# The low parts of the feed-forward's activations on VectorE, ahead of a step's second weight chunk

## What was changed

VectorE makes both low parts of a step's hid, each as soon as ScalarE's high part is there; GpSimd no longer does. Only the first chunk of a step stays between the halves; the second moves, on ScalarE behind the high copies and on VectorE behind the low parts.

```diff
@@ ScalarE, in ffn(s), after silu of half c
-                        for f in chunks[c:c + 1]:
-                            pair_values(f)
-                            if f + 1 < CHUNKS:
-                                pack(f + 1)
+                        if c == 0:
+                            for f in chunks[:1]:
+                                pair_values(f)
+                                if f + 1 < CHUNKS:
+                                    pack(f + 1)
...
                     for c in range(2):
                         act.wait_ge(hid_ready, 2 * s + c + 1)
                         copy(hid[s % 2][:, HI, c, :], hid_f[:, c, :]).then_inc(hid_hi, 1)
-                    for f in chunks[2:]:
+                    for f in chunks[1:]:
                         pair_values(f)
@@ VectorE, in ffn(s), after the product of half c
-                        for f in chunks[c:c + 1]:
-                            if f + 1 < CHUNKS:
-                                take_bits(f + 1)
-                            merge(f)
+                        if c == 0:
+                            for f in chunks[:1]:
+                                if f + 1 < CHUNKS:
+                                    take_bits(f + 1)
+                                merge(f)
...
-                    for f in chunks[2:]:
+                    for c in range(2):
+                        dve.wait_ge(hid_hi, 2 * s + c + 1)
+                        low(hid[s % 2][:, LO, c, :], hid_f[:, c, :], hid[s % 2][:, HI, c, :]).then_inc(hid_lo, 1)
+                    for f in chunks[1:]:
                         if f + 1 < CHUNKS:
                             take_bits(f + 1)
                         merge(f)
@@ GpSimd
             for s in range(FFN_STEPS):
-                for c in range(2):
-                    pool.wait_ge(hid_hi, 2 * s + c + 1)
-                    tensor(hid[s % 2][:, LO, c, :], hid_f[:, c, :], f32(hid[s % 2][:, HI, c, :]), ALU.subtract).then_inc(hid_lo, 1)
                 for f in ffn_chunks(s):
                     scale(f)
```

## The program it belongs to

```python
x = L0_attn_x                                     # 8 x 256 tokens, 512 wide
x = _layernorm(x + _L0_attn_ref(x, wq, wk, wv, wo))   # 32 query heads, 8 key heads, window 64
# feed-forward: 512 -> 1792 -> 512
Wg = dequant_nf4(gate_q, gate_absmax, (M, HD))    # NF4_CODE[q] * absmax of its block
Wu = dequant_nf4(up_q, up_absmax, (M, HD))
Wd = dequant_nf4(down_q, down_absmax, (HD, M))
g = jnp.einsum('bsh,mh->bsm', x, Wg)
u = jnp.einsum('bsh,mh->bsm', x, Wu)
h = jax.nn.silu(g) * u
x = _layernorm(x + jnp.einsum('bsm,hm->bsh', h, Wd))
```

## The kernel as it stood

| | |
|---|---|
| median of 3 runs | 1641.27 us (1639.09 to 1648.14) |
| profiled execution, its own time | 1642.42 us |
| its span | 1640.4 us |
| busy in the span: TensorE, VectorE, ScalarE, GpSimd | 96%, 72%, 61%, 62% |
| feed-forward matmuls in the span | from 1155.9 to 1627.7 us |
| granted TensorE clock, mean | 0.991 |

### Profiler output for the unedited kernel

One profiled execution on the slowest core, in us unless ns is written; L12 is line 12 of the kernel. 1 busy time (PEld: TensorE's weight loads), 2 busy tenths in 40 slices (PEclk: granted clock), 3 DMA queues, 4 the chain that ended last, 5 costly groups with the idle time before them and its releaser, 6 DMA issues.

```text
span 1640.4 us, 25775 instructions
## 1 busy us (share of the span) xinstructions
PE 1574.4 (96%) x7792; PEld 1320.6 (81%) x7792; DVE 1178.3 (72%) x2731; ACT 1004.6 (61%) x2952; POOL 1017.8 (62%) x1038
## 2 busy tenths in 40 slices
PE   8988999999999999999999999999999999999996
PEld 6877887888888887878888888787887778788885
DVE  5524887888777788877888888787866667667435
ACT  5436777777776776767777777665545445454212
POOL 1347786877776787767877778573254545546314
PEclk9999999999999999999999999999999999999998
DMA  8976555555646655765656555463133242442302
GB/s 293 314 273 215 170 174 156 167 162 153 185 148 203 194 158 163 224 198 149 188 148 178 148 181 156 144 196 115 49 128 125 94 141 78 142 141 90 108 1 103
DMA packets 174169, 260.51 MB, mean 159 GB/s; under 512 B 15568, under 2 KB 132432, under 8 KB 174032
## 3 DMA queue, kind: packets, MB, share of 16 engines
q1 hardware_dynamic: 174032, 258.86, 50.3%
HBM read 169.67 MB, written 89.13 MB: 158 GB/s over the span
## 4 chain that ended last, share of the span: by engine, by line
PE 61%; DVE 12%; ACT 8%; POOL 6%; issue 5%; DMA 5%; SPq 1%; ACTq 0%; DVEq 0%; POOLq 0%
PE ps L665 17%; PE ps L726 14%; PE ps L802 10%; PE ps L821 5%; PE ps L713 4%; PE ps L640 4%; DVE pair_value_mid L1157 3%; PE ps L680 3%; ACT pair_value_late L917 3%; DMA code_sb_late<-codes 2%; PE ps L700 2%; ACT pair_value_mid L917 2%; POOL hid L1381 2%; DVE probs L1172 1%; PE ps L682 1%
## 5 line engine op out<-in xcount | busy, mean ns | idle before, releaser
L665 PE MATMUL ps<-xc,wc 128*128 128x512 f32 x1680 | 438.2, 399 | 30.2 <-DVE c_sb L1087 18.4
L665 PEld LDWEIGHTS ps<-xc,wc 128*128 128x128 f32 x1680 | 306.1, 189 | 96.8 <-issue 33.6
L726 PE MATMUL ps<-wo_parts,o_parts 128*128 128x512 f32 x1536 | 375.4, 393 | 7.2 <-issue 7.1
L726 PEld LDWEIGHTS ps<-wo_parts,o_parts 128*128 128x128 f32 x1536 | 289.0, 189 | 71.6 <-issue 9.8
L802 PE MATMUL ps<-x_parts,ffn_w 128*128 128x512 f32 x1344 | 309.6, 389 | 0.0
L802 PEld LDWEIGHTS ps<-x_parts,ffn_w 128*128 128x128 f32 x1344 | 252.1, 188 | 52.3
L948 ACT ACTIVATE probs<-probs,neg_max 128x128 f32<-128x128 f32 x512 | 198.7, 392 | 101.7 <-DVE neg_max L1177 101.7
L1381 POOL TENSOR_TENSOR hid<-hid_f,hid 128x512 fp32r<-128x512 f32 x56 | 102.0, 1841 | 252.5 <-ACT hid L832 252.5
L1381 POOL TENSOR_TENSOR wo_parts<-wo_raw,wo_parts 128x512 fp32r<-128x512 f32 x64 | 94.4, 1475 | 166.5 <-ACT wo_parts L832 166.5
L1087 DVE TENSOR_TENSOR acc<-ps,acc 128x512 f32<-128x512 f32 x240 | 158.0, 679 | 47.3 <-PE ps L726 39.2
L1381 POOL TENSOR_TENSOR q_parts<-qk_raw,q_parts 128x512 fp32r<-128x512 f32 x128 | 177.1, 1389 | 17.1 <-ACT q_parts L832 16.6
(11 more groups left out here) (81 smaller groups left out, 2621.2 us busy)
## 6 DMA issues: line engine op xcount, KB each, us to landing
qk_scr<-c_sb SPq DMA_DIRECT2D x160, 256.0 KB, 3.2
qk_raw<-qk_scr SPq DMA_DIRECT2D x64, 640.0 KB, 4.5
v_parts<-v_scr SPq DMA_DIRECT2D x192, 128.0 KB, 2.9
ffn_w<-ffn_parts SPq DMA_DIRECT2D x21, 1024.0 KB, 8.5
w_raw<-w_units SPq DMA_DIRECT2D x40, 512.0 KB, 5.0
v_scr<-v_stage SPq DMA_DIRECT2D x32, 512.0 KB, 4.8
wo_raw<-w_o SPq DMA_DIRECT2D x64, 256.0 KB, 3.8
ffn_parts<-w_split_late SPq DMA_DIRECT2D x49, 256.0 KB, 2.8
```

The source lines that it names most:

```text
L665: mm = nc.tensor.matmul(to, wc[:, slot, s, k, :], xc[:, slot, m, k, :], start=(slot in (0, 1, 3) and k == 0 and n == 0), stop=(k == 1 and ...
L726: mm = nc.tensor.matmul(Y, o_half(n, tt)[:, s, h, :], wo_parts[:, (HQ * gq + h) % WO_RING, m, :], start=(h == 0 and k == 0), stop=(h == HQ ...
```

## Measured

The kernel now needs 0.81% less time.

The changed kernel takes 1629.9 us, the median of 6 runs (1625.93 to 1633.33), against 1641.59 us for the kernel before in 6 runs on the same chip. The ratio is 0.9919 with a 95% interval of 0.9898 to 0.9941: faster by 0.8%, 11.7 us by the medians. The profiled execution is the fastest of the six (1625.93 us, span 1624.1), so its own distance to the profile of before is larger, 16.3 us of span.

The account below looks back on a forecast made before the run. TensorE was taken to bound the feed-forward, with some 17 us of idle time as the most to win; 10 to 13 us would remain, a gain of about 4 us, giving 1637 us, range 1628 to 1649 us.

Parts of the forecast that it names:

- TensorE sets the end, nearly alone, and some 17 us is the most that can be won: Feed-forward: 28 TensorE steps of 16.32 us set the end; its idle waits, 7.2, 2.5 and 7.7 us, cap the gain.
- 10 to 13 us of idle time in place of 17: Feed-forward: TensorE idle time expected to remain, VectorE's additions still causing small waits; a gain of about 4 us.
- a loop of VectorE and ScalarE of 15.8 us: Feed-forward step with two chunks: 14.25 us of VectorE and ScalarE work plus about 1.5 us allowed, just under a step.
- win back only half a microsecond: Steps following one with three chunks (5 of 22, about 3.8 us more, overrunning) recover only half a microsecond each.
- the merges, 3.39 us for a chunk: VectorE's three merges of a chunk, at 1.13 us each, counted twice in the loop of a two-chunk step.
- the allowance: In the two-chunk loop: about 1.5 us for the copy, the packing and the semaphores.
- The low part at 0.68 us: VectorE's price per low-part subtraction, taken from its additions of the same shape: 1.4 us more a step, about 38 us in all.
- ScalarE's pair values wait less for their buffers: Feed-forward: GpSimd can scale chunks once merged, not behind a waiting low part, so ScalarE waits less; no size given.
- The strongest way to a slower kernel: Feed-forward loop longer than a step, 16.8 us on the mean; late VectorE additions cost TensorE about 10 us: 1651 us; slower 0.20.

## Looking back

### Why the prediction named the right side and too small a gain

The forecast was 1637 us, a gain of about 4 us, with the most likely outcome (0.56) a time within 0.5% of before. The measured 1629.9 us is a gain of 11.7 us, nearly three times as much. It lies in the stated range of 1628 to 1649 us, but 1.9 us from its fast end, and the working behind the forecast does not lead there.

The main cause of the 11.7 us is a place in GpSimd's queue. Before, GpSimd had to wait for ScalarE's high copies and make two low parts (4.0 us beside VectorE's merges) in each step before it could scale the step's chunks. Until then ScalarE could not refill the pair buffers: it waited 79.0 us for w_split. Its waits for codes were long too, 33.9 us. VectorE's merges and, behind them, its additions came late by that, and TensorE stood idle. Moving only the scaling of a step's first chunk ahead of the low parts, with the engines and the order of before, took 1630.36 us (ratio 0.9939, 0.9915 to 0.9963) and cut the 79.0 us to 1.1. Putting the waits and two subtractions of the same size back ahead of the scaling, with the low parts on VectorE, cost all of the gain and more: 1657.78 us, with 72.4 us of that wait.

Point by point:

- "TensorE sets the end, nearly alone, and some 17 us is the most that can be won" held. TensorE was idle for 7.2 + 2.5 + 7.7 us of waits before the down matmuls, and none of it is left. In the stretch from the first feed-forward matmul to the last that came to 11.1 us (471.65 to 460.53). Of these, 7.1 us had been gaps between matmuls (471.65 less 464.50 busy) and 4.0 us matmuls that took longer (464.50 against 460.53 busy), the longest down matmul 628 ns against 389 now; the waits of weight loads run partly beside waits of matmuls or other matmuls (at 1214.7 us of the trace before, one of each for the same step), so the 17.4 us of the sum are more than was lost, and the ceiling in this stretch was 11.1 us.
- The step that failed is the sum that left "10 to 13 us of idle time in place of 17". It rested on a loop of VectorE and ScalarE of 15.8 us for a step with two chunks, which would win back only half a microsecond in a step of 16.32 us. The changed kernel's timeline has a step where this loop is not held back by TensorE (the lines below): from the product at 1245.82 us to the end of the additions at 1255.25 are 9.4 us, and with a product (0.68), a bit expansion (0.42) and the first chunk's merges (2.6) the loop is 13.1 us. A step can win back about 3 us, so the steps with three chunks are absorbed. The step ahead of this one has three: its additions end 9.4 us after TensorE's start on the next step's matmuls (1242.48 and 1233.12), and those of the step shown 5.8 us after it (1255.25 and 1249.44), so 3.6 us were won back at once, where the sum allowed half a microsecond.

```profile
1240.01 2.47 DVE L1088 TENSOR_TENSOR acc<-ps,acc 128x512 f32<-128x512 f32 x4
...
1245.82 0.68 DVE L1325 TENSOR_TENSOR hid_f<-ps,silu_g 128x512 f32<-128x512 f32 x1
1246.42 2.02 DVE L1085 TENSOR_TENSOR hid<-hid_f,hid 128x512 fp32r<-128x512 f32 x2
1249.96 0.43 DVE L1144 TENSOR_TENSOR code_bits_late<-code_u_late,bit_of 128x256 int32<-128x256 int32 x1 [1.52 <-ACT code_u_late L832]
1250.30 2.57 DVE L1158 COPY_PREDICATED pair_value_late<-code_bits_late,pair_value_late 128x1024 f32<-128x1024 uint8 x3
1252.77 2.48 DVE L1088 TENSOR_TENSOR acc<-ps,acc 128x512 f32<-128x512 f32 x4
```

- Within that sum the mis-sized term is the merges, 3.39 us for a chunk from the mean of before (three at 1.13 us). That mean held a stretch which the change itself takes away: 4.48 us beside GpSimd's low parts, 2.6 us without. With two chunks that is 1.6 us of the 2.7 us that were too much; the rest is mostly the allowance and the additions (2.48 us for four, not 2.71). Even with merges of 3.39 us this sum would be 14.7 us, under a step, so the shorter merges widen the slack and do not decide.
- The low part at 0.68 us was too cheap: it took 1.00 us on the mean, as it now meets GpSimd's scaling; in the last steps, which have no chunks to scale, it took 0.69 us. That error went the other way, and it cost nothing, as it lay beside ScalarE's pair values: after two low parts VectorE still waited 1.52 us for ScalarE.
- "ScalarE's pair values wait less for their buffers" was the main cause, and it was written without a size: the 79.0 us of waits stood in the trace, 74.2 us of them in a row on record with the forecast, and the sum held no term for them. A row of waits on an engine that is not the bottleneck was taken for free.
- The strongest way to a slower kernel, VectorE late with its additions in every step, did not happen here (no wait of TensorE for them), but it is real: with the low parts on VectorE and the hold-up left in place TensorE waited 16.2 us for additions and 14.0 us for low parts.

The merges' shorter time is not what was won. With the merges as slow as ever (1170 ns) the kernel with the early scaling had the gain, and with two more subtractions on GpSimd, which nobody waits for, the merges went from 875 to 979 ns on the mean and the changed kernel lost nothing (1627.98 us). Nor is the order needed: the low parts on VectorE in the old order took 1630.29 us, and the new order with the low parts on GpSimd 1630.59 us. Each of the three ways ends the hold-up or makes it short, and then TensorE has almost no gap left to win, so they do not add.

About 2.5 us of the profiled gain is of another kind. GpSimd's normalizations of the last blocks stood behind the last low parts; before, all six ran in one piece from 1620.60 us, and the output was stored in one burst at the very end. Now they run as each block is ready and the stores are spread, in the profile of the changed kernel at 1578.98, 1595.30 and 1611.62 us:

```profile
1620.60 12.38 POOL L1520 TENSOR_SCALAR acc<-acc,mean_var,rstd 128x512 f32<-128x512 f32 x6
```

```profile
1578.98 4.41 POOL L1522 TENSOR_SCALAR acc<-acc,mean_var,rstd 128x512 f32<-128x512 f32 x2 [59.75 <-DVE rstd L1221]
1595.30 4.41 POOL L1522 TENSOR_SCALAR acc<-acc,mean_var,rstd 128x512 f32<-128x512 f32 x2 [11.91 <-DVE rstd L1221]
1611.62 4.41 POOL L1522 TENSOR_SCALAR acc<-acc,mean_var,rstd 128x512 f32<-128x512 f32 x2 [11.91 <-DVE rstd L1221]
```

The time behind the last matmul was 12.7 us before and 12.6 with the early scaling, where GpSimd keeps the low parts. It is 10.2 us in the three kernels where GpSimd neither makes them nor waits for the high copies; with that wait alone put back, all six ran in one piece again and it was 11.7 us. VectorE's last instruction comes 7.1 us behind the last matmul before and 7.0 now, so nearly all of the difference lies in what follows it, the end of the stores: 5.5 us before and 3.2 now. The timed runs are too scattered to show these 2.5 us by themselves.

What stays open is how much of the hold-up went over the pair buffers and how much over the codes, whose loads stand in one queue behind transfers that wait for the scaling. The two waits rose and fell together over most of the runs, if not in proportion. A third pair buffer would part them; no run has one. Open is also what part the contention has in the hold-up's length: two subtractions take 2.55 us alone and 4.0 us beside the merges, and no run has the old order in GpSimd's queue without the two meeting.

### What to carry to other kernels

An engine that works in program order passes on every wait in its queue: look at what stands behind an instruction that waits for another engine, and put work that is ready and frees a buffer ahead of it. A wait on an engine that is not the bottleneck deserves a term in the sum when it lies in a loop over a few buffers, because it takes away the slack with which the bottleneck is kept fed. A mean duration taken from a kernel in which two engines disturb each other is not the price in a kernel where one of them has left; read the price from single instructions, with and without the neighbour.

### What the runs showed of the hardware

VectorE's merges and GpSimd's subtractions of tiles in SBUF nearly take turns. Three merges of a chunk took 2.6 us alone and 4.48 us beside two subtractions; two subtractions took 2.55 us at the end of the kernel before, beside no merge, and 4.00 us beside merges. One behind the other would be 2.6 + 2.55 = 5.15 us, so most of the shorter work was added and not overlapped. VectorE's low parts, with both operands in SBUF, took 0.69 us while GpSimd had nothing to do and 1.00 us on the mean beside its scaling. VectorE's additions, with one operand in PSUM, stayed at 677 and 682 ns, though many of them ran beside GpSimd's scaling (in the trace before those at 1227.24 us, with scaling from 1226.99 us on). The Trainium skill says on the page "SBUF — State Buffer", section "Who interferes with whom", that a VectorE instruction with two inputs in SBUF contends with a GpSimd instruction that reads SBUF. It says there too that one with at most one such input does not, outside VectorE's two-port modes. The trace agrees, for predicated copies too, and the second half of it can be seen in the additions.
